# Second expert layer: router logits as four products of 128 tokens side by side, and another order of work on four engines

### What is the reference?

```python
x = L0_attn_x                                   # (2, 2048, 256) float32, 4096 tokens
x = x + 0.5 * ffn(layernorm(x), wg, W, b)       # first expert layer
x = x + attention(layernorm(x), Wq, Wkv, Wo)    # 16 heads of 16, causal
x = x + 0.5 * ffn(layernorm(x), wg, W, b)       # second expert layer: the change is here

def ffn(x, wg, W, b):                           # 8 experts, capacity C = 4096 / 8 = 512
    logits = xt @ wg                            # (4096, 256) @ (256, 8)
    probs = softmax(logits)
    idx = argmax(probs)
    mask = one_hot(idx, 8)
    locations = cumsum(mask, axis=0) - mask     # place of a token in its expert's queue
    mask = mask * (locations < C)
    gate = sum(probs * mask)
    # each kept token goes to slot (expert, location); out = gate * (x @ W[e].T + b[e])
```

### Which lines change?

The logits of a block were, for each of two halves of the contraction, one product of 512 tokens into 32 rows of PSUM; now each is four products of 128 tokens into four groups of 32 rows, so that a block's logits lie on 128 partitions and one transpose of 128x128 turns them (before: four transposes of 128 tokens for all blocks of a round). The choice of the expert and the slot each use one VectorE operation less. The order of the calls changes on TensorE, VectorE, GpSimd and ScalarE.

```diff
--- before.py
+++ after.py
@@ -1309,12 +1309,12 @@
         mo = Moments(nc, st, tag, m, SIZES, True)
         xn = sb("xn", [P, 4, BT, D], F32)
         xt = sb("xt", [P, 4, KC, BLOCK], F32)
-        lgs = sb("lgs", [2 * COLS, 2, BLOCK], F32)
+        lgs = sb("lgs", [P, 2, 2, P], F32)
         z, ez, pick, ranked, at = (sb(n, [P, TILES, EXPERTS], F32) for n in ("z", "ez", "pick", "ranked", "at"))
         mask = sb("mask", [P, TILES, EXPERTS], BF16)
         before = sb("count", [P, NR + 1, EXPERTS], F32)
-        lmax, se, gate, cm, loc, keep, base, slotf, drop = (
-            sb(n, [P, TILES], F32) for n in ("lmax", "se", "gate", "cm", "loc", "keep", "base", "slotf", "drop"))
+        lmax, se, gate, cm, loc, keep, base, slotf = (
+            sb(n, [P, TILES], F32) for n in ("lmax", "se", "gate", "cm", "loc", "keep", "base", "slotf"))
         slot = m.slot
         weights = sb("we", [P, EXPERTS, KC, D], F32)
         bias = sb("be", [P, EXPERTS, D], F32)
@@ -1325,8 +1325,8 @@
         ob = [st.enter_context(nc.psum_tensor(f"{tag}_o{n}", [P, HALF, D], F32)) for n in range(OBANKS)]
         xtp = st.enter_context(nc.psum_tensor(f"{tag}_xtp", [P, KC, BLOCK], F32))
         pos = st.enter_context(nc.psum_tensor(f"{tag}_pos", [P, NR, 3 * COLS], F32))
-        lgt = st.enter_context(nc.psum_tensor(f"{tag}_lgt", [2 * COLS, BLOCK], F32))
-        lg = st.enter_context(nc.psum_tensor(f"{tag}_lg", [P, 2, BT, 2, COLS], F32))
+        lgt = st.enter_context(nc.psum_tensor(f"{tag}_lgt", [P, 2, P], F32))
+        lg = st.enter_context(nc.psum_tensor(f"{tag}_lg", [P, 2, 2, P], F32))
         xetp = [xtp[:, u, :].rearrange("p (c t) -> p c t", c=KC) for u in range(2)]
         yp = ob[:2]
         (y_ready, x_ready, counted, xn_ready, xtp_ready, xt_ready, lgt_ready, lgs_ready, lg_ready, chain, z_ready,
@@ -1396,18 +1396,13 @@
 
                 dve.wait_ge(lg_ready, r + 1)
                 b, tiles = SIZES[r] // BT, AT[r]
-                logits = lg[:, r % 2, :, 0:b, 0:EXPERTS].rearrange("p t b e -> p b t e")
-
-                def blocks(a):
-                    return a.rearrange("p (b t) e -> p b t e", b=b)
-
-                link(nc.vector.tensor_reduce(lmax[:, tiles].rearrange("p (b t) -> p b t", b=b), logits, AX.X, ALU.max))
-                nc.vector.tensor_tensor(blocks(z[:, tiles, :]), logits, blocks(wide(lmax, r)), ALU.subtract)\
-                    .then_inc(z_ready, 1)
+                logits = lg[:, r % 2, 0:b, :].rearrange("p b (t x) -> p (b t) x", t=BT)[:, :, 0:EXPERTS]
+                link(nc.vector.tensor_reduce(lmax[:, tiles], logits, AX.X, ALU.max))
+                nc.vector.tensor_tensor(z[:, tiles, :], logits, wide(lmax, r), ALU.subtract).then_inc(z_ready, 1)
                 dve.wait_ge(z_ready, r + 1)
 
-                link(nc.vector.tensor_scalar(pick[:, tiles, :], z[:, tiles, :], 0.0, None, ALU.is_ge))
-                link(nc.vector.tensor_tensor(ranked[:, tiles, :], pick[:, tiles, :], m.rank[:, 0:SIZES[r], :], ALU.mult))
+                link(nc.vector.scalar_tensor_tensor(out=ranked[:, tiles, :], in0=z[:, tiles, :], scalar=0.0,
+                                                    in1=m.rank[:, 0:SIZES[r], :], op0=ALU.is_ge, op1=ALU.mult))
                 link(nc.vector.tensor_reduce(cm[:, tiles], ranked[:, tiles, :], AX.X, ALU.max))
                 nc.vector.tensor_tensor(mask[:, tiles, :], ranked[:, tiles, :], wide(cm, r), ALU.is_equal)\
                     .then_inc(mask_ready, 1)
@@ -1415,8 +1410,8 @@
             def place(r):
 
                 tiles, entries = AT[r], SIZES[r] * EXPERTS
-                link(nc.vector.tensor_scalar(base[:, tiles], cm[:, tiles], -float(CAP), float(CAP * EXPERTS),
-                                             ALU.mult, ALU.add))
+                link(nc.vector.tensor_scalar(base[:, tiles], cm[:, tiles], -float(CAP),
+                                             float(CAP * EXPERTS + 2 * TOKENS), ALU.mult, ALU.add))
                 dve.wait_ge(pos_ready, r + 1)
                 dve.wait_ge(mask_ready, r + 1)
                 counts = pos[:, r, 0:entries].rearrange("p (i e) -> p i e", e=EXPERTS)
@@ -1433,11 +1428,8 @@
                 link(nc.vector.scalar_tensor_tensor(out=m.X[:, tiles, GATE], in0=gate[:, tiles], scalar=0.5,
                                                     in1=keep[:, tiles], op0=ALU.mult, op1=ALU.mult))
                 link(nc.vector.tensor_tensor(slotf[:, tiles], base[:, tiles], loc[:, tiles], ALU.add))
-
-                link(nc.vector.tensor_scalar(drop[:, tiles], keep[:, tiles], -2.0 * TOKENS, 2.0 * TOKENS,
-                                             ALU.mult, ALU.add))
-                nc.vector.tensor_tensor(slot[:, tiles], slotf[:, tiles], drop[:, tiles], ALU.add)\
-                    .then_inc(slot_ready, 1)
+                nc.vector.scalar_tensor_tensor(out=slot[:, tiles], in0=keep[:, tiles], scalar=-2.0 * TOKENS,
+                                               in1=slotf[:, tiles], op0=ALU.mult, op1=ALU.add).then_inc(slot_ready, 1)
 
             nc.vector.memset(before[:, 0, :], 0.0).then_inc(counted, 1)
             dve.wait_ge(counted, 1)
@@ -1452,31 +1444,31 @@
             mo.combine(dve, 1)
             add(4)
             mo.shift(dve, 1)
+            choose(0)
             add(5)
-            choose(0)
+            place(0)
             add(6)
-            place(0)
+            choose(1)
             add(7)
             mo.combine(dve, 2)
-            choose(1)
+            place(1)
             add(8)
             mo.shift(dve, 2)
-            place(1)
             add(9)
             add(10)
+            choose(2)
             add(11)
+            place(2)
             mo.combine(dve, 3)
-            choose(2)
             add(12)
             mo.shift(dve, 3)
-            place(2)
             add(13)
             add(14)
+            choose(3)
             add(15)
+            place(3)
             mo.combine(dve, 4)
-            choose(3)
             mo.shift(dve, 4)
-            place(3)
             choose(4)
             place(4)
 
@@ -1516,17 +1508,18 @@
             mo.gpsimd(pool, 1)
             window(0)
             window(1)
-            mo.gpsimd(pool, 2)
             pool.wait_ge(m.filled[1], 16 * FILLS)
             scatter(0)
             window(2)
             window(3)
+            mo.gpsimd(pool, 2)
             scatter(1)
+            scatter(2, slice(0, BT))
             mo.gpsimd(pool, 3)
-            scatter(2, slice(0, BT))
+            scatter(2, slice(BT, None))
+            scatter(3, slice(0, BT))
             mo.gpsimd(pool, 4)
-            scatter(2, slice(BT, None))
-            scatter(3)
+            scatter(3, slice(BT, None))
             scatter(4)
             pool.wait_ge(m.stored, 16 * BLOCKS)
 
@@ -1561,11 +1554,11 @@
                 nc.scalar.activation(xt[:, k % 4, :, :], xtp[:, :, :], ACT.Copy).then_inc(xt_ready, 1)
 
             def copy_logits(r):
-                rows = SIZES[r] // BT * COLS
+                b = SIZES[r] // BT
                 act.wait_ge(lgt_ready, r + 1)
                 if r >= 2:
                     act.wait_ge(lg_ready, r - 1)
-                nc.scalar.activation(lgs[0:rows, r % 2, :], lgt[0:rows, :], ACT.Copy).then_inc(lgs_ready, 1)
+                nc.scalar.activation(lgs[:, r % 2, 0:b, :], lgt[:, 0:b, :], ACT.Copy).then_inc(lgs_ready, 1)
 
             def exponential(r):
                 act.wait_ge(z_ready, r + 1)
@@ -1578,9 +1571,12 @@
                     normalise(k)
                     copy(k)
                 copy_logits(r)
+                if r:
+                    exponential(r)
                 if r + 1 < NR:
                     normalise(FIRST[r + 1])
-                exponential(r)
+                if not r:
+                    exponential(r)
 
             def slots_normalise(u):
                 act.wait_ge(xe_in[load_of(u)], 16)
@@ -1632,19 +1628,18 @@
                     pe.wait_ge(lgs_ready, r)
                 pe.wait_ge(xt_ready, k + 1)
                 for c in range(KC):
-                    done = pe.matmul(lgt[b * COLS:(b + 1) * COLS, :], m.wg[:, c, :], xt[:, k % 4, c, :],
-                                     start=(c == 0), stop=(c == KC - 1))
+                    for t in range(BT):
+                        done = pe.matmul(lgt[t * COLS:(t + 1) * COLS, b, :], m.wg[:, c, :],
+                                         xt[:, k % 4, c, t * P:(t + 1) * P], start=(c == 0), stop=(c == KC - 1))
                 if b == SIZES[r] // BT - 1:
                     done.then_inc(lgt_ready, 1)
 
             def turn_logits(r):
-                rows = SIZES[r] // BT * COLS
                 pe.wait_ge(lgs_ready, r + 1)
                 if r >= 2:
                     pe.wait_ge(z_ready, r - 1)
-                for t in range(BT):
-                    done = pe.transpose(lg[:, r % 2, t, 0:rows // COLS, :].rearrange("p b e -> p (b e)"),
```

(39 more changed lines are left out.)

### Where does the old version spend its time?

How to read it: one execution, slowest core, us unless ns; L and a number is a source line. 1 busy time by engine, 2 the same in 40 slices (tenths; PEclk the granted TensorE clock), 3 DMA queues, 4 the chain that set the end, 5 groups by cost and what they waited for, 6 DMA issues and landing times. The chain is left out here.

```text
span 1185.0 us, 35958 instructions
## 1 busy us (share of the span) xinstructions
PE 1038.8 (88%) x14846; PEld 501.6 (42%) x14846; DVE 885.4 (75%) x2426; ACT 725.5 (61%) x949; POOL 317.9 (27%) x467
## 2 busy tenths in 40 slices
PE   4558587897999999999999999999999999998393
PEld 2337233332444543544444444444354443265173
DVE  5426446777999999999999999999999992066153
ACT  4435354333776767767777777777776778824261
POOL 2730765221111210212211212111021121125645
PEclk9869899997999999999999999999999999999697
DMA  9464376235230320331130132031033000034462
GB/s 341 148 207 152 94 239 201 100 134 145 74 152 5 87 60 7 87 80 24 50 99 8 32 90 69 7 101 48 4 84 80 24 16 9 6 114 139 175 204 75
DMA packets 88783, 111.78 MB, mean 94 GB/s; under 512 B 30895, under 2 KB 72901, under 8 KB 88334
## 3 DMA queue, kind: packets, MB, share of 16 engines
q1 hardware_dynamic: 80256, 91.26, 25.7%
q0 software_dynamic: 6144, 16.28, 4.1%
q10 hardware_dynamic: 2220, 1.96, 0.6%
HBM read 58.56 MB, written 47.33 MB: 89 GB/s over the span
## 5 line engine op out<-in xcount | busy, mean ns | idle before, releaser
L1112 ACT ACTIVATE at_e<-at_s 128x1024 f32<-128x1024 f32 (+3 forms) x640 | 538.0, 895 | 207.7 <-PE at_s L1266 207.5
L590 DVE TENSOR_REDUCE pm<-at_b 128x1 f32<-128x512 f32 x714 | 468.9, 685 | 28.7 <-PE at_b L579 26.6
L579 PE MATMUL at_b<-k,q 96*32 96x512 bf16 (+3 forms) x4704 | 383.8, 353 | 14.4 <-DVE pm L591 5.0
L1266 PE MATMUL at_s<-q,k 99*32 99x512 bf16 (+3 forms) x5120 | 352.6, 349 | 4.7 <-ACT at_e L1112 3.4
L1239 PE MATMUL at_o<-at_e,v 128*32 128x512 f32 (+3 forms) x2560 | 299.6, 530 | 0.0
L1087 POOL TENSOR_SCALAR_AFFINE_SELECT at_e<-at_e 128x256 f32<-128x256 f32 x256 | 102.5, 406 | 595.8 <-ACT at_e L1112 592.8
L579 PEld LDWEIGHTS at_b<-k,q 96*32 96x32 bf16 x4704 | 132.3, 95 | 254.9 <-DVE pm L590 116.4
L591 DVE CUSTOM_DVE_ANT_0 at_junk<-at_b,maskneg 128x128 bf16<-128x128 f32 (+1 forms) x462 | 220.5, 485 | 17.3 <-issue 13.1
L1266 PEld LDWEIGHTS at_s<-q,k 99*32 99x32 bf16 x5120 | 139.6, 97 | 120.8 <-ACT at_e L1112 39.1
L1239 PEld LDWEIGHTS at_o<-at_e,v 128*32 128x32 f32 x2560 | 81.9, 111 | 42.9 <-ACT osb L1103 4.3
L691 POOL TENSOR_TENSOR AT<-pr_rest,AT 128x1024 bf16<-128x1024 f32 x16 | 34.2, 2136 | 66.6 <-ACT AT L742 66.6
(11 more groups left out here) (168 smaller groups left out, 892.6 us busy)
## 6 DMA issues: line engine op xcount, KB each, us to landing
slots<-empty SPq DMA_DIRECT2D x16, 520.0 KB, 7.7
f_xe<-slots SPq DMA_DIRECT2D x14, 520.0 KB, 8.4
q_parts<-AT SPq DMA_DIRECT2D x8, 768.0 KB, 3.6
q<-q_parts SPq DMA_DIRECT2D x32, 192.0 KB, 3.2
k_parts<-AT SPq DMA_DIRECT2D x8, 768.0 KB, 3.6
k<-k_parts SPq DMA_DIRECT2D x32, 192.0 KB, 3.4
f_we<-w_t SPq DMA_DIRECT2D x2, 2048.0 KB, 14.9
slot_rows<-f_ye SPq DMA_DIRECT2D x16, 256.0 KB, 2.1
```

The source lines that it names most:

```text
L579: last = pe.matmul(bank[q:q + cols, 0:width], m.Q[s][0:ROWS, w, h, t % BT * P + q:t % BT * P + q + cols], m.K[s][0:ROWS, c, h, 0:width], s ...
L590: return nc.vector.tensor_reduce(out, bank[:, 0:width], AX.X, ALU.max)
L1112: nc.scalar.activation(ex[n % ERING][:, 2 * half:2 * half + 2, off:WIN], score[half][:, :, off:WIN], ACT.Exp).then_inc(exp_done, 1)
L1266: last = pe.matmul(score[half][k:k + COLS, h, off:WIN], K[s][:, kb // BT, hh, key:key + COLS], Q[s][:, w, hh, off:WIN], start=True, stop=True)
```

### What were the times without the change?

| what | before |
|---|---|
| median of 3 runs | 1186.52 us (1186.51 to 1188.15) |
| profiled execution | 1186.89 us, span 1185.0 us |
| PE busy | 1038.8 us (88%) |
| DVE busy | 885.4 us (75%) |
| ACT busy | 725.5 us (61%) |
| POOL busy | 317.9 us (27%) |
| logits, count and scatters of the second layer | about 1049 to 1127 us of the span |
| output stage of the experts | about 1127 to 1185 us of the span |

### Faster or slower?

The edit cost 1.9% of the run time.

The changed kernel takes 1210.12 us (median of 4 runs, 1206.20 to 1213.18) against 1186.76 us for the kernel before beside it: a ratio of 1.0193, 95% interval 1.0175 to 1.0212, so about 23 us slower. The profiled execution of the changed kernel took 1206.2 us (span 1204.5 us), the quickest of its four, so its trace accounts for 19.5 us of the difference (1204.5 - 1185.0).

A forecast was written before the change was run, and what follows sets the result against it. The prediction took the second expert layer's loop through all engines, shift to shift, to set the end: 17.1 us added in two loops, less 1 and 4.5, about 11.5 us slower, so 1198 us, range 1191 to 1204.

The forecast's parts named there:

- that GpSimd would hold up the next round: Second expert layer: four scatters at 1.28 us, 5.1 us, would stand before the power (1.7 us) that the next shift needs.
- what the new form gives back: Logits of the second expert layer: 0.6 us a block instead of about 1.9; the last stretch gives back 4.5 us.
- The last stretch from shift to slots: From the last round's shift to the last slots: from 18.5 us to about 14, as no projection stands in it.
- the loop at 23 us: Shift to shift: 16 us to slots, 5.1 of scatters, 1.7 of power and the shift; 7.6 and 9.5 us more.
- a little: TensorE idling more between rounds may lower its clock and add a little time; no number given.
- the first of the shifts 1 us earlier: The first of the consecutive shifts in the second expert layer would come perhaps 1 us earlier.
- the sum: Whole kernel: 17.1 - 1 - 4.5, about 11.5 us slower.
- The other side: Shorter products pull slots of rounds two and three ahead, scatters finish before the power's input; about 1181 us; faster 0.07.

### Why the prediction had the side right and the size wrong

**The main cause.** The changed order of calls puts the shift of a round of eight tiles behind the slots of the round before and four of its scatters (the shift is the VectorE operation that the next round's normalising needs; the slots are the places to which GpSimd's scatters write the rows). Counting rounds from 0, the slots of round 2 came 3.6 us behind the shift of round 3 in the kernel before (1082.00 us), and 7.5 us ahead of it in the changed one. The kernel before:

```profile
1085.62 0.17 DVE L1439 TENSOR_TENSOR slot<-f_slotf,f_drop 128x8 int32<-128x8 f32 x1
```

With the old orders the new products cost nothing. With the four orders of before and the new products, transposes and shorter VectorE chains kept, the kernel took 1178.18 us, 0.63% faster than before; with the changed orders it took 1210.12 us, 1.93% slower. (The changed orders with the old products were not run.) Put back step by step, the orders were worth, as differences of the ratios to the kernel before: GpSimd's 0.94% (11 us), then TensorE's 0.60% (7 us), then VectorE's and ScalarE's together 1.02% (12 us). The shares depend on the order of the steps: with GpSimd's order left changed, putting TensorE's back brought 0.39%, and the intervals of the two ratios overlap; and with GpSimd's put back, putting VectorE's back without TensorE's gained nothing (1202.77 us instead of 1196.95).

**Right: that GpSimd would hold up the next round.** The prediction said that four scatters at 1.28 us now stand between the slots of a round and the power of the next, GpSimd's operation on the variance that the shift waits for. They do. Timeline of the changed kernel: the slots of round 2, counted from 0 (L1431), the variance of round 3 (L226), the scatters of round 2, the power (L231) and the shift of round 3.

```profile
1083.52 0.17 DVE L1431 SCALAR_TENSOR_TENSOR slot<-f_keep,f_slotf 128x8 int32<-128x8 f32 x1
...
1084.44 0.23 DVE L226 TENSOR_SCALAR f_var_eps<-f_work 128x8 f32<-128x8 f32 x1
1084.46 0.97 POOL L1502 DMA_INDIRECT slots<-X,slot  x1 [13.69 <-DVE slot L1431]
...
1085.74 0.97 POOL L1502 DMA_INDIRECT slots<-X,slot  x1 [0.30 <-issue]
1087.02 0.97 POOL L1502 DMA_INDIRECT slots<-X,slot  x1 [0.30 <-issue]
1088.30 0.97 POOL L1502 DMA_INDIRECT slots<-X,slot  x1 [0.30 <-issue]
1089.27 1.71 POOL L231 TENSOR_TENSOR X<-f_var_eps,neghalf 128x8 f32<-128x8 f32 x1
1091.01 0.18 DVE L238 SCALAR_TENSOR_TENSOR X<-f_mean,X 128x8 f32<-128x8 f32 x1 [4.96 <-POOL X L231]
```

The power's input is ready at 1084.67 us, and the power starts at 1089.27, as soon as the fourth scatter is through. From slots to shift it is 7.5 us in both loops; 7.0 was forecast (5.1 + 1.7 and the shift). With GpSimd's order alone put back it was 2.9 us in both, and the kernel took 1196.95 us.

**Right: what the new form gives back.** A block's logits were put at 0.6 us, and took 0.65 at full clock. The last stretch from shift to slots fell from 18.4 to 14.1 us: 4.5 less was forecast, from a reading of 18.5, and 4.3 came. With the new products and the four old orders it was 15.0 us, so 3.4 us came with the form alone; the second block's product there took 1.08 us, at a lower clock, instead of 0.64. The Trainium skill, page "TensorEngine Tiling (Array Packing)", section "Key Properties", says that tiles of the array can load weights and multiply in parallel; the trace agrees: sixteen pieces of 128 columns took 0.65 us, and four of 512, as many columns in all, took 1.90 us in the kernel before:

```profile
1071.02 1.90 PE L1635 MATMUL f_lgt<-f_xt,router 128*32 128x512 f32 x4
```

**Wrong: the loop at 23 us.** This is the step that failed most. The loop, from one round's shift to the next, came to 24.6 and 26.9 us, 5.5 us more in sum. Its part from shift to slots had been put at 16 us with two projections in it, and was 17.1 and 19.4 us. The first is 3.0 us more than the last stretch, which has no projection (14.1 us); 2 had been allowed. In the second loop the lower clock is what was added. Timeline of TensorE, a logits product and the projection behind it in either loop, with the wait ahead of the second, and then two stretches by window (length, busy of PE, PEld, DVE, ACT, POOL, granted clock, DMA):

```profile
1074.70 0.65 PE L1632 MATMUL f_lgt<-f_xt,router 128*32 128x128 f32 x16 [1.11 <-ACT f_xt L1554]
1075.28 1.99 PE L1610 MATMUL f_o<-w,AT 128*128 128x256 f32 x8
...
1091.96 2.07 PE L1620 MATMUL f_xtp<-ident_f,f_xn 128*128 128x128 f32 x8 [7.84 <-ACT f_xn L1540]
...
1099.34 1.08 PE L1632 MATMUL f_lgt<-f_xt,router 128*32 128x128 f32 x16 [1.11 <-ACT f_xt L1554]
1100.35 3.78 PE L1610 MATMUL f_o<-w,AT 128*128 128x256 f32 x8
```

```profile
1074.00:1080.00 6.00, 4.52 (x34) 3.51 (x35) 2.52 (x9) 1.29 (x3) 0.00 (x0) 1.00 0.00 0
1091.00:1104.00 13.00, 9.72 (x57) 6.82 (x58) 1.53 (x4) 6.47 (x11) 3.95 (x4) 0.50 0.24 83
```

In the second loop, the projection in the same place took 3.78 instead of 1.99 us, the same product 1.08 instead of 0.65, at a granted clock of 0.50, that is 1.2 of 2.4 GHz, after TensorE had waited 7.8 us for the normalised rows. These two rows make 2.2 us, as much as the second loop is longer than the first; ahead of them (8.3 us from the shift) and behind them (6.2 us from the next add to the slots) the two loops take the same time. The first loop's clock was at 0.50 too, but back at 1.00 by 1074 us. From shift to shift the mean granted clock was 1.00 in both loops before, and 0.78 and 0.63 after: with the longer waits came a lower clock, which the prediction named as "a little" and put no number to. Filling TensorE's two long gaps with useless products did not bring the time down (1208.05 us): the granted clock still averaged 0.58 in the 12 us of sparse work behind the first filling.

**Wrong: the first of the shifts 1 us earlier.** It came 1.1 us later, counted from the first add of projected rows, although the logits in front of it were shorter; with the new products and the four old orders it came 4.0 us earlier. The order of calls had moved two window operations of GpSimd, multiplications of attention rows, to where VectorE combines the statistics, and VectorE got stuck beside them; VectorE's slots, an add and the shift stand behind that in its program. Timeline of the changed kernel, VectorE's combine (L219 and L220) and GpSimd's window operations (L883):

```profile
1059.31 3.12 DVE L219 TENSOR_SCALAR f_mean<-f_work 128x8 f32<-128x8 f32 x1
1059.90 2.50 POOL L883 TENSOR_TENSOR AT<-AT,w 128x512 f32<-128x512 f32 x2
1062.35 0.15 DVE L220 SCALAR_TENSOR_TENSOR f_work<-f_work 128x8 f32<-128x8 f32 x1
```

An operation that takes 0.17 us with GpSimd's order put back lasted 3.12 us, and ended within 0.03 us of the end of GpSimd's pair (1062.40 us). The Trainium skill, page "SBUF — State Buffer", section "Who interferes with whom", says that VectorE and GpSimd share a pair of ports to SBUF under an exclusive lock, so that the second to come is blocked until the first is done; the trace agrees that VectorE's operation ended only with GpSimd's pair (1062.43 and 1062.40 us), but by its rows VectorE's had started 0.59 us ahead of that pair, so which came first is not shown, and no run isolated the lock as the cause. With GpSimd's order alone put back, the shift came 2.9 us earlier.

**Wrong: the sum.** 11.5 us were forecast. In the profiled execution the touched stretch is 19.4 us longer: the two loops 5.5 us and the first shift 2.1 us more than forecast, the last stretch 0.2 us less given back (7.8 together). Another 4 us separate this execution (1206.2 us) from the median (1210.1); they fell in executions that left no trace, with mean granted clocks of 0.931 to 0.938 beside 0.942, and which stretch they fell in is open.

**The other side.** 1181 us was given for the case that scatters are through before the power's input is ready. The slots never came early: combine stands behind place on VectorE, so the input is ready about 1 us after the slots, and in both loops the first scatter had started by then.

### What carries over to other kernels?

Where several engines form a loop, put on each engine first what the next round of the loop waits for, and the by-products (here scatters and slots, which nothing in the loop needs) behind it; here 5.1 us of scatters ahead of the power made the way from slots to shift 4.6 us longer (7.5 us beside 2.9). Orders on different engines fit together or not: with GpSimd's order put back, VectorE's old order without TensorE's took 1202.77 us where leaving both changed took 1196.95, so try them as a set. A change of form and a change of order should be timed apart: here the form with the old orders was 0.63% faster, and the changed orders hid it.

### What did the runs show of the hardware that was not expected?

A VectorE operation on 128x8 elements lasted 3.12 us instead of 0.17 while GpSimd ran two multiplications of SBUF tiles of 128x512 (2.50 us). The same pair held other small operations of VectorE in other runs: one of 2.82 us with TensorE's order alone put back, one of 3.18 us with TensorE's gaps filled, and with GpSimd's and VectorE's orders put back the shift itself, 3.03 us:

```profile
1073.71 3.03 DVE L238 SCALAR_TENSOR_TENSOR X<-f_mean,X 128x8 f32<-128x8 f32 x1
1074.21 2.50 POOL L883 TENSOR_TENSOR AT<-AT,w 128x512 f32<-128x512 f32 x2
```

And 60 useless products right in front of sparse work did not keep TensorE's clock up: the granted clock was 1.00 while they ran, and 0.58 on average in the 12 us after.
